# Attention in units of two heads instead of four, with a reordered start

**Profiler page.** The page is one execution under the profiler, slowest core; times in us unless marked ns, Lnnn a source line. Parts: engine busy times, 40 slices in busy tenths (PEclk is TensorE's granted clock), DMA queues, the critical chain, the costliest instruction groups (busy, mean ns, idle before and its releaser), DMA issues. The chain is left out here.

```text
span 405.0 us, 4496 instructions; the slowest of 8 cores (387.9 to 405.0 us)
## 1 busy us (share of the span) xinstructions
PE 278.6 (69%) x1489; PEld 154.2 (38%) x1489; DVE 248.0 (61%) x570; ACT 168.4 (42%) x333; POOL 191.1 (47%) x147
## 2 busy tenths in 40 slices
PE   0898854947995887898699689996196253018637
PEld 0387731113321332333243356885143020017526
DVE  0384324954359679679645270199918599999640
ACT  0123444006523733654487233132144958478011
POOL 0591008004799999999500305050002459769202
PEclk9999965555759899999899899999569755555859
DMA  7698442291000044600300000000000000000000
GB/s 170 203 225 223 120 106 61 80 236 49 0 0 2 0 94 76 236 13 2 106 3 2 1 1 2 0 2 1 0 26 0 0 0 0 1 2 0 0 0 13
DMA packets 13620, 20.81 MB, mean 51 GB/s; under 512 B 5789, under 2 KB 10573, under 8 KB 13078
## 3 DMA queue, kind: packets, MB, share of 16 engines
q1 hardware_dynamic: 12614, 19.13, 18.6%
q10 hardware_dynamic: 976, 1.33, 1.1%
HBM read 18.01 MB, written 2.50 MB: 51 GB/s over the span
## 5 line engine op out<-in xcount | busy, mean ns | idle before, releaser
L1296 DVE CUSTOM_DVE_ANT_0 psum<-psum,bias_q 128x640 f32<-128x640 f32 x80 | 64.9, 840 | 45.1 <-PE psum L230 45.0
L230 PE MATMUL psum<-arena 114*128 114x512 bf16 (+1 forms) x160 | 44.0, 373 | 18.6 <-ACT arena L1391 7.5
L1402 ACT ACTIVATE arena<-psum 128x640 f32<-128x640 f32 x60 | 41.0, 704 | 36.8 <-DVE psum L1313 33.8
L1240 PE MATMUL psum<-arena 114*128 114x128 bf16 (+3 forms) x152 | 35.6, 307 | 10.7 <-ACT arena L1402 7.8
L1515 POOL TENSOR_TENSOR bias_k<-bias_q,arena 128x512 f32<-128x512 f32 x26 | 32.8, 1278 | 19.9 <-ACT bias_q L1701 15.6
L1313 DVE TENSOR_TENSOR psum<-psum,bias_q 128x384 f32<-128x384 f32 (+1 forms) x60 | 31.3, 527 | 16.6 <-PE psum L1240 16.4
L1581 PE MATMUL psum<-arena,picks 96*128 96x128 bf16 (+1 forms) x59 | 15.9, 387 | 36.3 <-ACT bias_q L1701 18.6
L1822 DVE TENSOR_TENSOR_SCAN late<-psum,bias_k 128x512 f32<-128x512 f32 x32 | 37.3, 1205 | 5.5 <-ACT psum L1695 3.8
L1695 ACT ACTIVATE psum<-arena,a_rep 128x512 f32<-128x512 f32 (+1 forms) x64 | 32.1, 531 | 16.8 <-DVE late L1822 13.2
L212 POOL TENSOR_TENSOR arena<-arena 128x384 f32<-128x384 f32 (+2 forms) x24 | 15.9, 664 | 35.4 <-ACT arena L205 34.9
L230 PEld LDWEIGHTS psum<-arena 114*128 114x128 bf16 x160 | 10.7, 106 | 56.0 <-DVE small L1296 20.3
(11 more groups left out here) (188 smaller groups left out, 611.8 us busy)
## 6 DMA issues: line engine op xcount, KB each, us to landing
bias_q<-strip_dram SPq DMA_DIRECT2D x4, 768.0 KB, 10.5
arena<-in_x SPq DMA_DIRECT2D x4, 512.0 KB, 6.5
arena<-qk_dram SPq DMA_DIRECT2D x8, 240.0 KB
arena<-qk_dram SPq DMA_DIRECT2D x8, 160.0 KB
wfc<-in_wfc SPq DMA_DIRECT2D x1, 1024.0 KB, 18.0
wpj<-in_wpj SPq DMA_DIRECT2D x1, 1024.0 KB, 10.6
late<-in_wfc SPq DMA_DIRECT2D x1, 1024.0 KB, 5.3
late<-in_wpj SPq DMA_DIRECT2D x1, 1024.0 KB, 7.3
```

The lines of the kernel that those rows point to most:

```text
L230: last = pe.matmul(out[:, a:min(a + 512, n)], lhsT, rhs[:, a:min(a + 512, n)], start=start, stop=stop)
L1240: last = pe.matmul(slot(e)[:, c0:c1], lhsT, stack[0:ROWS, s, 0, hh, c0:c1], start=True, stop=True)
L1296: dve.tensor_tensor_reduce(out=slot(e)[:, 0:L], in0=slot(e)[:, 0:L], in1=bias_q[:, w0:w0 + L], scale=1.0, scalar=LOWEST, op0=ALU.add, op1= ...
L1402: act.activation(probs[n % NP][:, 0:tokens], slot(e)[:, 0:tokens], ACT.Exp).then_inc(exp_done, 1)
```

**Timings so far.**

| | value |
|---|---|
| median of 3 runs | 408.05 us |
| the profiled execution's own time | 407.06 us |
| its span on the slowest core (core 3) | 405.0 us |
| spans of the even cores 0, 2, 4, 6 | 400.0, 400.8, 397.0, 387.9 us |
| spans of the odd cores 1, 3, 5, 7 | 404.0, 405.0, 403.8, 402.4 us |
| granted TensorE clock, even / odd cores | 0.849 to 0.865 / 0.810 to 0.814 |
| TensorE matmuls busy, core 3 | 278.6 us (69%) |
| VectorE / ScalarE / GpSimd busy, core 3 | 248.0 / 168.4 / 191.1 us |

**Reference program.**

```python
h = tok(x)                                   # einsum 'bhid,oi,od->bho', gives 512 tokens
h = concatenate([h, txt], axis=1)            # 640 tokens of width 256, four batch elements
h = h + attention(layernorm(h))              # 16 heads of 16 channels, the part that changes
h = h + spiking_ffn(layernorm(h))
h = h + state_space(layernorm(h))
h = h + bit_linear_ffn(layernorm(h))

def attention(x):
    q, k, v = split(x @ w_qkv.T)                         # each [B, 16, 640, 16]
    scores = q @ k.T * 16 ** -0.5 + bias[bucket(k_pos - q_pos)]
    return (softmax(scores) @ v) @ w_proj.T + b_proj     # softmax over 640 keys
```

**Modification.**

`HB = 2` takes the place of `HG = 4` as the number of heads whose maxima, split, turn and exponentials are done together; the stack is still loaded, and the result normalized (`keep`, `den`), for four heads. The product with v is issued for two heads at a time. The absolute values of `wpj2`, and ScalarE's wait for its load, move behind the third exponential, and the extra matmuls for the ternary weights are set at other places of the list. Each side of a stack load is four transfers, each one run of equally spaced rows, where it was three with a pattern of one more level; the blocks pair the parts of query and key in another order with the same six products. SyncE no longer waits for stack load 0 before it issues load 1, nor for load 1 before the stores of parts 2 and 3. Two loads of x, that of the text and that of the identity move from before the branch to behind it, and the copy for role 1 stands first.

```diff
         def first_loads(sp, act):
             sp.dma_start(wd, t["wd"].rearrange("d e -> (d e)").unsqueeze(0)).then_inc(wd_in, 16)
             sp.dma_start(ws, t["ws"]).then_inc(mix_in, 16)
-            for i in range(2):
-                sp.dma_start(xt[:, i, :, :], t["x"][i]).then_inc(x_in[i], 16)
             act.dma_start(tab, t["table"]).then_inc(consts_in, 16)
             act.dma_start(onehot, t["onehot"]).then_inc(consts_in, 16)
-            act.dma_start(h[:, NT - 1, :], t["txt"]).then_inc(txt_in, 16)
-            act.dma_start(ident[:, :], t["ident"]).then_inc(ident_in, 16)
 
         first_loads(nc.sync, nc.scalar)
         role = nc.values_load(t["role"], min_val=0, max_val=1)
...
         def mix_sync(sp):
-            for i in range(2, img_tiles):
+            for i in range(img_tiles):
...
         def mix_act(act):
+            act.dma_start(h[:, NT - 1, :], t["txt"]).then_inc(txt_in, 16)
+            act.dma_start(ident[:, :], t["ident"]).then_inc(ident_in, 16)
...
-        with nc.If(role == 0):
+        with nc.If(role == 1):
+            layers(list(range(NT)), [NT - 1])
+        with nc.Else():
             layers(list(range(NT - 1)), list(range(NT - 1)))
-        with nc.Else():
-            layers(list(range(NT)), [NT - 1])
...
     LEAD, AHEAD = 2, 3
-    units, max_units, tokens = HG * NT, HG * tiles, tiles * P
+    HB = 2
+    NB, per_group = H // HB, HG // HB
+    units, max_units, tokens = HB * NT, HB * tiles, tiles * P
...
-    for g in range(NG):
-        if g:
-            later += [("split", g, 0)]
-        turns = [("turn", g, hh) for hh in range(HG)]
-        maxima = [("max", g + 1, i) for i in range(max_units if g + 1 < NG else 0)]
-        for i in range(max(len(maxima), LEAD + HG)):
+    for b in range(NB):
+        if b:
+            later += [("split", b, 0)]
+        turns = [("turn", b, hh) for hh in range(HB)]
+        maxima = [("max", b + 1, i) for i in range(max_units if b + 1 < NB else 0)]
+        for i in range(max(len(maxima), LEAD + HB)):
             later += maxima[i:i + 1]
-            if LEAD <= i < LEAD + HG:
+            if LEAD <= i < LEAD + HB:
                 later.append(turns[i - LEAD])
-    n_first = later.index(("turn", 0, HG - 1)) + 1
+    n_first = later.index(("turn", 0, HB - 1)) + 1
     events += later[:n_first]
     later, n_exp, done, tail = later[n_first:], 0, 0, []
-    starts = [later.index(("turn", g, HG - 1)) + 1 for g in range(1, NG)]
+    starts = [later.index(("turn", b, HB - 1)) + 1 for b in range(1, NB)]
...
+    def ends_group(k):
+        return k % (NT * per_group) == NT * per_group - 1
+
+    for b in range(NB):
         for i in range(units):
-            events.append(("exp", g, i))
+            events.append(("exp", b, i))
             n_exp += 1
             events += tail
             tail = []
-            if n_exp > LAG and (n_exp - LAG) % HG == 0:
-                k = (n_exp - LAG) // HG - 1
+            if n_exp > LAG and (n_exp - LAG) % HB == 0:
+                k = (n_exp - LAG) // HB - 1
                 events.append(("value", k // NT, k % NT))
-            if n_exp > LAG + 1 and (n_exp - LAG - 1) % HG == 0:
-                k = (n_exp - LAG - 1) // HG - 1
+            if n_exp > LAG + 1 and (n_exp - LAG - 1) % HB == 0:
+                k = (n_exp - LAG - 1) // HB - 1
                 events.append(("value_end", k // NT, k % NT))
-                if k % NT == NT - 1:
-                    events.append(("keep", k // NT, 0))
-                    tail = [("den", k // NT, 0)]
+                if ends_group(k):
+                    events.append(("keep", k // NT // per_group, 0))
+                    tail = [("den", k // NT // per_group, 0)]
...
-    FIRST_EXTRA = 2
-    at = [n for n, e in enumerate(events) if e[0] == "exp"][FIRST_EXTRA]
-    events = events[:at] + [x for n, e in enumerate(events[at:]) for x in (extras[n:n + 1] + [e])]
+    ABS_AT, EXTRA_AT = 2, [1, 3, *range(12, 12 + len(extras) - 2)]
+    at = [n for n, e in enumerate(events) if e[0] == "exp"]
+    for x, n in reversed(list(zip(extras, EXTRA_AT))):
+        events.insert(at[n], x)
...
-    last_use = {g: number[("exp", g, units - 1)] for g in range(NG)}
+    last_use = {g: number[("exp", (g + 1) * per_group - 1, units - 1)] for g in range(NG)}
...
-    loads = 2 * 3 + 2
+
+    STACK_RUNS = (((0, 0, 2), (2, 0, 1), (3, 0, 1), (4, 1, 2)), ((0, 0, 2), (2, 1, 2), (4, 0, 1), (5, 0, 1)))
+    loads = len(STACK_RUNS[0]) + len(STACK_RUNS[1]) + 2
...
                 for side in range(2):
-                    for blk, prt, n in ((0, 0, 3), (3, 1 - side, 2), (5, 2 - 2 * side, 1)):
+                    for blk, prt, n in STACK_RUNS[side]:
                         first = ((side * KC + g * HG * DH // P) * 3 + prt) * P + g * HG % (P // DH)
-                        src = bass.AP(qk_dram.tensor, first * L,
-                                      [[side * P * L, n], [P // DH * L, DH], [1, HG * L]])
+                        src = bass.AP(qk_dram.tensor, first * L, [[P // DH * L, n * DH], [1, HG * L]])
...
             load(0)
-            sp.wait_ge(stack_in[0], 16 * loads)
             load(1)
-            sp.wait_ge(stack_in[1], 16 * loads)
             store(2)
...
             first_sum, first_rank = extras.index(("sum", 0, 0)), extras.index(("rank", 0, 0))
-            pool.wait_ge(extra_out, first_sum + 3)
-            for means in (prep["scale"], prep["scale2"]):
-                step(pool.tensor_scalar(means, means, 1e-5, None, ALU.max))
+            pool.wait_ge(extra_out, first_sum + 2)
+            step(pool.tensor_scalar(prep["scale"], prep["scale"], 1e-5, None, ALU.max))
...
+            pool.wait_ge(extra_out, first_sum + 3)
+            step(pool.tensor_scalar(prep["scale2"], prep["scale2"], 1e-5, None, ALU.max))
...
                     if kind == "value":
-                        pe.wait_ge(exp_done, g * units + (i + 1) * HG)
-                        if i == 0 and g:
+                        pe.wait_ge(exp_done, b * units + (i + 1) * HB)
+                        if i == 0 and g and b % per_group == 0:
                             pe.wait_ge(kept, g)
                     a, z = (0, 512) if kind == "value" else (512, tokens)
-                    for hh in range(HG if a < z else 0):
-                        n = nth[("exp", g, i * HG + hh)]
+                    for hh in range(b % per_group * HB, (b % per_group + 1) * HB) if a < z else ():
+                        n = nth[("exp", b, i * HB + hh % HB)]
                         last = pe.matmul(pair[3][32 * hh:32 * hh + 32, a:z],
...
-            act.wait_ge(pj_in, 16)
-            take_abs(range(KC, 2 * KC))
...
+                    if n == ABS_AT:
+                        act.wait_ge(pj_in, 16)
+                        take_abs(range(KC, 2 * KC))
```

More of the change, by code:

```diff
@@ L965, in attention @@
             done = upto
-    events += [("value", NG - 1, NT - 1), ("value_end", NG - 1, NT - 1), ("keep", NG - 1, 0), ("den", NG - 1, 0)]
+    finished = {(kind, e[1], e[2]) for e in events for kind in (e[0],) if kind in ("value", "value_end")}
+    for k in range(NB * NT):
+        for kind in ("value", "value_end"):
+            if (kind, k // NT, k % NT) not in finished:
+                events.append((kind, k // NT, k % NT))
+    events += [("keep", NG - 1, 0), ("den", NG - 1, 0)]
     extras = ([("sum", 0, i) for i in range(3)] + [("rank_in", 0, 0)] + [("rank", 0, i) for i in range(2 * KC)])
-    FIRST_EXTRA = 2
-    at = [n for n, e in enumerate(events) if e[0] == "exp"][FIRST_EXTRA]
-    events = events[:at] + [x for n, e in enumerate(events[at:]) for x in (extras[n:n + 1] + [e])]
+    ABS_AT, EXTRA_AT = 2, [1, 3, *range(12, 12 + len(extras) - 2)]
+    at = [n for n, e in enumerate(events) if e[0] == "exp"]
+    for x, n in reversed(list(zip(extras, EXTRA_AT))):
+        events.insert(at[n], x)
     number, order, nth, seen = {}, [], {}, {}
@@ L982, in attention @@
             seen[kind] = nth[e] + 1
-    last_use = {g: number[("exp", g, units - 1)] for g in range(NG)}
+    last_use = {g: number[("exp", (g + 1) * per_group - 1, units - 1)] for g in range(NG)}
     mx = small[:, 128:128 + max_units]
     mrest = small[:, 160:160 + max_units]
-    rden = small[:, 192:192 + max_units].rearrange("p (t g o) -> p t g o", t=tiles, g=HG)
+    rden = small[:, 192:192 + HG * tiles].rearrange("p (t g o) -> p t g o", t=tiles, g=HG)
     mparts = mparts[:, 0:max_units, :]
-    loads = 2 * 3 + 2
+    STACK_RUNS = (((0, 0, 2), (2, 0, 1), (3, 0, 1), (4, 1, 2)), ((0, 0, 2), (2, 1, 2), (4, 0, 1), (5, 0, 1)))
+    loads = len(STACK_RUNS[0]) + len(STACK_RUNS[1]) + 2
     mix = prep["mix"]
@@ L1190, in _ @@
             for e in events:
-                kind, g, i = e
+                kind, b, i = e
+                g = b // per_group
                 s = g % SLOTS
@@ L1212, in _ @@
                 elif kind == "max":
-                    hh, qt = i % HG, i // HG
-                    if i == 0:
+                    hh, qt = b % per_group * HB + i % HB, i // HB
```

(54 more changed lines are left out.)

**Outcome.** Change in run time: +1.8%.

The changed kernel took 415.23 us, the median of 4 runs (413.49 to 417.73), against 408.39 us before (406.38 to 409.94, 4 runs): a ratio of 1.0175, 95% interval 1.0105 to 1.0244. It is slower, by 1.8%, where 400 us was forecast.

The account below looks back on a forecast made before the run. The slowest, odd core was taken to set the end, with attention up to about 225 of 405 us. Earlier first exponential -24, start -1, added work net +17 sum to -8, so 400 us, 388 to 412 in 8 of 10 cases.

Parts of the forecast that it names:

- about half to fall into the gaps: Attention on the odd core: of 31 to 41 us added work, about half hides in idle time, leaving some 17 us net.
- ten maxima that had run alone now among the exponentials: VectorE in attention: ten maxima move from before the first exponential to among the exponentials, costing 8 us.
- four more splits: Attention: four additional splits of the maxima, costing 3 us.
- products: Product with v on TensorE: two heads take nearly four heads' time, so twenty more steps cost 20 to 30 us.
- the busy shares of 82 and 83%: Attention stage: TensorE taken as 82% busy and VectorE as 83%.
- The gain before the first exponential's scores: Odd core's attention: fewer maxima first, no wpj2 wait, faster stack load; about 24 us earlier, plus 1 us at the start.
- the start of the odd core up to the branch and behind it: Odd core passes the branch earlier than 8 to 10 us, but transfers set the pace from 20 to 40 us: 1 us.
- the 5 that were expected: Stack load before the first maximum: it left most transfer engines idle and should land some 5 us earlier.
- The path to the slower side: TensorE, with products doubled, limits the whole attention and nothing is absorbed: -24 + 31 = +7, about 415 us.
- The chance of 0.18: Whole kernel: the chance given to its being slower by over 1%.

**Why the prediction was wrong.**

Forecast were 400 us; it took 415.2 us, 1.8% slower than before.

- **The main cause of the slowdown is the pairs.** With the number of heads handled together set back from 2 to 4, and nothing else, the kernel took 397.1 us, 18 us less than the changed one and 2.2% less than before. The largest part of the 18 us that a run shows by itself is the product with v: issued for two heads at a time within a kernel of four, it alone took the time from 397.1 to 407.6 us, 10.5 us. Four heads side by side in TensorE's columns take 1.07 + 0.43 us per key tile, two take 1.05 + 0.41, so twenty steps more are 29 us of TensorE. The page TensorE: Matmul & The Clock Gate of the Trainium skill, section "Why this matters for your kernels", says it in general: outputs in distinct groups of 32 PSUM partitions run at once. The trace agrees.
- **The step that failed: "about half to fall into the gaps".** The prediction priced what the pairs add at 31 to 41 us (ten maxima that had run alone now among the exponentials, 8; four more splits, 3; products, 20 to 30) and counted 17 of it. Measured from the first exponential to the last reciprocal, the mean of the odd cores went from 130.8 to 163.1 us, 32 us more, and on core 3 35 us more: about the whole list. The half was right for one term: the products' 29 us of TensorE lengthened this loop by 13 (130.4 to 143.4 us, products for two heads alone in a kernel of four). It was wrong for the others. The splits took 11.5 us more (10.5 to 22.0 us), not 3, and the maxima are 8 at full price. 13 + 11.5 + 8 is 32.5, about what the loop grew by (32.3). Only the 13 was measured alone; that splits and maxima count in full is concluded from the sum, not shown by a run. That the busy shares of 82 and 83% offered little room has a likely reason in the waits: three engines hand work to each other in one order with three PSUM slots, and with more to do VectorE's bias waited 33.6 us for scores in place of 16.6, and ScalarE 48.1 us for the bias in place of 33.8.
- **The splits were mis-sized, but GpSimd isn't what makes pairs lose.** Eight splits took 22.0 us, the mean of the odd cores, where four took 10.5, since a step that meets a GpSimd operation waits for its end (2.21 us for ten columns, 0.17 with GpSimd idle). But with GpSimd's steps for the ternary weights cut to one column, which leaves that computation out, pairs were still 20.8 us slower than four heads (400.9 against 380.1 us), and GpSimd's steps cost four heads 17 us and pairs 14 us.
- **The start was priced too low.** The gain before the first exponential's scores was said to be 25 us; on core 3 it was 30. One of the 25 was for the start of the odd core up to the branch and behind it, as transfers were taken to set the pace there. In the trace this stretch gained 6.6 us: the first load of the stack was issued at 45.45 us in place of 52.08. Its chain begins with GpSimd and not with transfers: GpSimd's first work behind the branch came at 2.25 us in place of 10.21, and TensorE's first matmuls, which wait for it, at 3.34 in place of 10.66. The stack load itself gave 6.5 us more, 7.3 us from its first issue to the first scores (45.45 to 52.77) in place of 13.9 (52.08 to 65.93), near the 5 that were expected. Together with the wait for `wpj2` that is gone, this is why the kernel of four heads with the new start gains 2.2%: its first exponential came at 78.8 us in place of 95.7, the mean of the odd cores, and its loop was as long as before.
- **A term at the end was left out.** The odd cores took 3 us more behind VectorE's last work (on core 3 6.0 us in place of 2.6), in the kernel of four heads with the new start as well. It goes with the place of their copy of the code, not with the pairs.
- **The path to the slower side was named, and at 415 us.** It was said for "products doubled and nothing absorbed". That the time came out there is in part luck: the products were half absorbed, the start gained 6 us more than in that sum, and larger splits and the longer end filled it up again. The chance of 0.18 was too small.
- **Open.** Of the 18 us, some 8 us are not the products, by the times (407.6 to 415.2). The splits and the maxima are large enough for it, and so are the seams between pairs: eight times maxima, split, turn and first exponentials follow each other with waits, not four. No run took them apart. The granted clock in the loop is a rival for a part of it: 0.88 to 0.90 with pairs, 0.92 to 0.93 with four heads. In another execution, with pairs and GpSimd's steps short, two cores that differed by 0.05 in it differed by 6 us in the loop (141.1 and 147.0). Whether the pairs lower the clock or the clock only differed wasn't tried.

**What to carry to other kernels.**

Smaller units start a pipeline earlier, but look for the operations whose cost is per step and not per unit: the small matmuls packed side by side cost the same for two heads as for four here (1.05 and 1.07 us), so halving the unit doubled them. Small steps on VectorE are such operations too. Don't take idle shares as room in a chain of engines that hand work to each other in a fixed order; price added work at its full time there, and give the part that may be absorbed the smaller chance: here half of one term was absorbed, and nothing of the rest can be seen to have been. When a change bundles an earlier start with a new order, time them apart: here the first gained 2.2% and the second lost more than that.

**What the hardware showed unexpectedly.**

- Tiny casts on VectorE (128x10) took up to 2.3 us, 13 times their 0.17 us, where a long GpSimd operation ran, and ended with it. Subtractions of the same size with both operands in SBUF did so too. The changed kernel, core 3:

```profile
75.52 2.37 POOL L1136 TENSOR_TENSOR late<-late 128x1024 f32<-128x1024 f32 x1 [12.93 <-ACT late L1371]
75.72 2.20 DVE L1315 TENSOR_TENSOR small<-small,mparts 128x10 f32<-128x10 f32 x1
```

  With GpSimd's steps for the ternary weights cut to one column (that computation is left out) the kernel of four heads went from 397.1 to 380.1 us; the splits are 8.8 us of that, and the granted clock in the loop was 0.99 to 1.00 in place of 0.92 to 0.93.
- The stack loads read the same bytes. Windows of core 3 (PE, PEld, DVE, ACT, POOL, clock, share of the DMA engines, GB/s), before:

```profile
50.00:60.00 10.00, 5.49 (x12) 3.87 (x12) 2.38 (x3) 4.43 (x9) 0.00 (x0) 0.66 0.47 120
60.00:70.00 10.00, 3.87 (x12) 1.04 (x12) 3.20 (x9) 4.81 (x5) 8.45 (x3) 0.61 0.16 41
...
57.00:58.00 1.00, 1.00 (x4) 0.82 (x3) 0.00 (x0) 0.38 (x1) 0.00 (x0) 0.50 1.22 251
...
61.00:62.00 1.00, 0.00 (x0) 0.00 (x0) 0.00 (x0) 1.00 (x2) 1.00 (x1) 1.00 0.17 67
```

  and after:

```profile
48.00:50.00 2.00, 2.00 (x6) 1.55 (x6) 0.00 (x0) 0.39 (x1) 0.00 (x0) 0.50 0.97 220
50.00:52.00 2.00, 2.00 (x6) 1.26 (x4) 0.00 (x0) 0.39 (x1) 0.00 (x0) 0.50 1.03 210
```

  The first load before, in patterns whose outermost level had 3, 2 or 1 entries, came to 251 GB/s for a microsecond and then ran on at 51 to 67 GB/s from 59 to 64 us, with 0.13 to 0.21 of the engines' time. After, single runs of 32 or 16 rows, with the waits between the loads gone too, moved 210 to 220 GB/s with all of it; nothing else was issued meanwhile in either. The page DMA: Bandwidth & Descriptors of the Trainium skill, section "Rules for kernel authors", says that the outermost dimension, if it has more than one entry, sets how many of the 16 engines a transfer uses. The rows fit that; the pattern and the waits weren't tried one by one.
- Which copy of the code stands first matters at both ends. The first work of GpSimd behind the branch, and the matmuls that wait for it. Before, core 3 (its copy second), then core 2 (its copy first):

```profile
10.21 0.20 POOL L458 MEMSET late<- 128x128 f32 x1 [9.78 <-issue]
10.66 3.75 PE L478 MATMUL psum<-y_ft,late 1*128 1x512 f32 x4 [10.66 <-POOL shifts L460]
```

```profile
2.40 0.20 POOL L458 MEMSET late<- 128x128 f32 x1 [1.97 <-issue]
```

  After, core 3 (its copy first), then core 2 (its copy second):

```profile
2.25 0.20 POOL L454 MEMSET late<- 128x128 f32 x1 [1.82 <-issue]
3.34 3.75 PE L474 MATMUL psum<-y_ft,late 1*128 1x512 f32 x4 [3.34 <-POOL shifts L456]
```

```profile
6.40 0.20 POOL L454 MEMSET late<- 128x128 f32 x1 [5.98 <-issue]
```

  With the copy first GpSimd began at 2.2 to 2.9 us, with the old transfers ahead of the branch (even cores before) as well as with fewer (odd cores after). With the copy second it began at 8.8 to 12.0 us behind the old transfers (odd cores before) and at 5.7 to 6.4 us behind fewer (even cores after). So being first was enough for the early start; fewer transfers ahead go with some 4 us less on a copy that stands second. At the end it is the other way round. From the end of VectorE's last work to the end of the span it took 2.2 to 3.1 us on the odd cores before (copy second) and 5.6 to 6.0 after (copy first), and 5.9 to 6.9 on the even cores before (copy first) and 2.5 to 4.2 after (copy second). The last record of the trace on core 3 after is a branch instruction of TensorE of 3.3 us; the views leave branches out. A likely reading is the jump over the second copy. The order of the copies alone wasn't tried.
